# The chain of an attention head on later steps, its second exponential in two halves, and node scores in plain fp32

## What was changed

- A head's local scores move from lags 29 and 31 to 35 and 38, its first exponentials from 30 and 32 to 36 and 39. The second exponential, one instruction over both halves at lag 33, becomes two of half the size at 37 and 40. The weighted values move from 35 to 47, the total, the transpose and the product from 36, 38 and 39 to 48, 50 and 51.
- The transposes T0 and T1, which lay between q0 and q1, come behind d0. So q1, k0, k1 and d0 start on steps 32, 36, 40 and 43 (before: 40, 44, 48 and 52), T0 and T1 on 45 and 49 (before: 32 and 36). Job q0 stays on step 28.
- The transposed rows are written once, in fp32, by ScalarE (two buffers); the split into a high and a low part, with its VectorE subtraction, goes, and the node scores become four plain fp32 matmuls for a job in place of twelve with split operands. The last two batches keep the split.
- The maxima move from steps 18, 34, 50, 66 to 24, 40, 56, 72, the node scores from 42, 58, 74, 90 to 48, 64, 80, 96.

```diff
 JOBS = {
-    0: ["V0", "V1", "V2", "R3", "V3", "V4", "S0", "q0", "T0", "T1", "q1", "k0", "k1", "d0", "K0", "X0", "X1"],
-    1: ["O0", "O1", "O2", "O3", "X2", "X3", "R0", "q0", "T0", "T1", "q1", "k0", "k1", "d0", "R1", "R2"],
+    0: ["V0", "V1", "V2", "R3", "V3", "V4", "S0", "q0", "q1", "k0", "k1", "d0", "T0", "T1", "K0", "X0", "X1"],
+    1: ["O0", "O1", "O2", "O3", "X2", "X3", "R0", "q0", "q1", "k0", "k1", "d0", "T0", "T1", "R1", "R2"],
 }
 START = {
-    0: [0, 4, 8, 12, 16, 20, 24, 28, 32, 36, 40, 44, 48, 52, 53, 57, 61],
-    1: [0, 4, 8, 12, 16, 20, 24, 28, 32, 36, 40, 44, 48, 52, 53, 61],
+    0: [0, 4, 8, 12, 16, 20, 24, 28, 32, 36, 40, 43, 45, 49, 53, 57, 61],
+    1: [0, 4, 8, 12, 16, 20, 24, 28, 32, 36, 40, 43, 45, 49, 53, 61],
 }
...
-LAST_NODES = (42, 58)
-LAST_TREE, LAST_PLACE, LAST_SCATTER, EARLY_SCATTERS = 0, 7, 25, 6
-MAX_AT = (18, 34, 50, 66)
+LAST_NODES = (48, 64)
+LAST_TREE, LAST_PLACE, LAST_SCATTER, EARLY_SCATTERS = 2, 7, 25, 6
+MAX_AT = (24, 40, 56, 72)
...
-WIN_LAGS = (29, 31)
-EXP_LAGS, EXP2_LAG = (30, 32), 33
-PV_LAG, TOTAL_LAG, TURN_LAG, ATT_LAG = 35, 36, 38, 39
+WIN_LAGS = (35, 38)
+EXP_LAGS, EXP2_LAGS = (36, 39), (37, 40)
+PV_LAG, TOTAL_LAG, TURN_LAG, ATT_LAG = 47, 48, 50, 51
...
                     for c in (0, 1):
-                        ins = three(p_node[:, 48 * t:48 * t + 48], rt_hi[:, c, cols], rt_lo[:, c, cols],
-                                    node_hi[:, c, :], node_lo[:, c, :], c == 0, c == 1)
+                        ins = nc.tensor.matmul(p_node[:, 48 * t:48 * t + 48], rows_t[i % 2][:, c, cols],
+                                               node_t[:, c, :], start=c == 0, stop=c == 1)
...
-                pe.wait_ge(s_ww, k + 1)
+                pe.wait_ge(s_ww, 2 * k + 2)
...
                 elif kind == "R":
-                    wait(act, s_rn, 4 * (b - 2 + g) + i)
-                    nc.scalar.activation(rt_hi[:], p_job[:].rearrange("p (c n) -> p c n", c=2),
-                                         ACT.Copy).then_inc(s_jact, 1)
+                    wait(act, s_rn, 4 * (b - 2 + g) + i - 1)
+                    nc.scalar.activation(rows_t[i % 2][:], p_job[:].rearrange("p (c n) -> p c n", c=2),
+                                         ACT.Copy).then_inc(s_jdone, 1)
...
-                    for w, o, h in late(b, g, s, EXP2_LAG):
-                        second_exponential(GH * w + h, h)
+                        for w, o, h in late(b, g, s, EXP2_LAGS[half]):
+                            second_exponential(GH * w + h, h, half)
...
-            def second_exponential(k, h):
-
-                act.wait_ge(s_e1, 2 * k + 2)
-                weights = w_win[:, h % 2, :, 0:WIN]
+            def second_exponential(k, h, half):
+
+                act.wait_ge(s_e1, 2 * k + half + 1)
+                weights = w_win[:, h % 2, NBLK // 2 * half:NBLK // 2 * half + NBLK // 2, 0:WIN]
                 nc.scalar.activation(weights, weights, ACT.Exp).then_inc(s_ww, 1)
...
-                elif kind == "R":
-                    nc.vector.tensor_tensor(rt_lo[:], p_job[:].rearrange("p (c n) -> p c n", c=2),
-                                            rt_hi[:].bitcast(F32), ALU.subtract).then_inc(s_jdone, 1)
```

More of the change, by code:

```diff
@@ L55 @@
 JOBS = {
-    0: ["V0", "V1", "V2", "R3", "V3", "V4", "S0", "q0", "T0", "T1", "q1", "k0", "k1", "d0", "K0", "X0", "X1"],
-    1: ["O0", "O1", "O2", "O3", "X2", "X3", "R0", "q0", "T0", "T1", "q1", "k0", "k1", "d0", "R1", "R2"],
+    0: ["V0", "V1", "V2", "R3", "V3", "V4", "S0", "q0", "q1", "k0", "k1", "d0", "T0", "T1", "K0", "X0", "X1"],
+    1: ["O0", "O1", "O2", "O3", "X2", "X3", "R0", "q0", "q1", "k0", "k1", "d0", "T0", "T1", "R1", "R2"],
 }
 START = {
-    0: [0, 4, 8, 12, 16, 20, 24, 28, 32, 36, 40, 44, 48, 52, 53, 57, 61],
-    1: [0, 4, 8, 12, 16, 20, 24, 28, 32, 36, 40, 44, 48, 52, 53, 61],
+    0: [0, 4, 8, 12, 16, 20, 24, 28, 32, 36, 40, 43, 45, 49, 53, 57, 61],
+    1: [0, 4, 8, 12, 16, 20, 24, 28, 32, 36, 40, 43, 45, 49, 53, 61],
 }
 LAST_JOBS = {
-    (B - 1, 1): (["O0", "O1", "O2", "O3", "R0", "R1", "T0", "T1", "R2", "R3"], [0, 4, 8, 12, 24, 28, 32, 36, 40, 44]),
+    (B - 1, 1): (["O0", "O1", "O2", "O3", "R0", "R1", "R2", "R3", "T0", "T1"], [0, 4, 8, 12, 29, 33, 37, 41, 45, 49]),
     (B, 0): (["K0"], [4]),
 }
-LAST_NODES = (42, 58)
-LAST_TREE, LAST_PLACE, LAST_SCATTER, EARLY_SCATTERS = 0, 7, 25, 6
-MAX_AT = (18, 34, 50, 66)
+LAST_NODES = (48, 64)
+LAST_TREE, LAST_PLACE, LAST_SCATTER, EARLY_SCATTERS = 2, 7, 25, 6
+MAX_AT = (24, 40, 56, 72)
 PROJ = "qkd"
-WIN_LAGS = (29, 31)
-EXP_LAGS, EXP2_LAG = (30, 32), 33
-PV_LAG, TOTAL_LAG, TURN_LAG, ATT_LAG = 35, 36, 38, 39
+WIN_LAGS = (35, 38)
+EXP_LAGS, EXP2_LAGS = (36, 39), (37, 40)
+PV_LAG, TOTAL_LAG, TURN_LAG, ATT_LAG = 47, 48, 50, 51
 VALUES_AT = (24, 45)
@@ L83 @@
 SPREAD_AT, NORM_FIRST = 18, 20
-NODES_AT = (42, 58, 74, 90)
-TREE_AT, PLACE_AT, SCATTER_AT, SCATTER_EVERY = 27, 56, 74, 4
+NODES_AT = (48, 64, 80, 96)
+TREE_AT, PLACE_AT, SCATTER_AT, SCATTER_EVERY = 34, 56, 74, 4
 PLACE_STEPS = [0, 1, 2, 13, 14, 15, 17, 65, 66, 67]
@@ L116, in starts_at, with splits_before @@
     return START[g] if b < B else []
+def splits_before(b, g, j):
+    n = 0
+    for bb in range(-1, B + 2):
+        for gg in (0, 1):
+            for jj, name in enumerate(names_at(bb, gg)):
+                if (bb, gg, jj) >= (b, g, j):
+                    return n
+                plain = name[0] == "R" and (bb, gg) != (B - 1, 1)
+                if name[0] in SPLIT_JOBS and not plain and present(name, bb, gg):
+                    n += 1
+    return n
 def before(kinds, b, g, j):
@@ L271, in window_attention @@
         at_lo = sb("at_lo", [P, 2, S], F32R)
-        rt_hi = sb("rt_hi", [P, 2, 2 * P], F32R)
-        rt_lo = sb("rt_lo", [P, 2, 2 * P], F32R)
+        rows_t = [sb(f"rows_t{i}", [P, 2, 2 * P]) for i in (0, 1)]
         node_raw = above[0:NETS * NODE_PAD, 3, 0:C]
+        node_t = sb("node_t", [P, 2, NETS * NODE_PAD])
         node_hi = sb("node_hi", [P, 2, NETS * NODE_PAD], F32R)
@@ L390, in window_attention @@
         jobs_done = before(ALL_JOBS, B + 1, 1, 0)
-        hi_done = before(SPLIT_JOBS, B + 1, 1, 0)
+        hi_done = splits_before(B + 1, 1, 0)
         y_last = y[:, last % 2]
@@ L863, in job @@
                     wait(pe, s_jdone, before(ALL_JOBS, b, g, j))
-                    if j and names_at(b, g)[j - 1] == "k1":
-                        wait(pe, s_kdiff, before("k", b, g, j) // 2)
+                    if j and names_at(b, g)[j - 1] == "d0":
+                        wait(pe, s_kdiff, before("d", b, g, j))
                     if kind == "T":
@@ L927, in unit @@
                     ins.then_inc(s_nt, 1)
-                    pe.wait_ge(s_nlo, 1)
+                    pe.wait_ge(s_nlo, 2)
                 for s in range(STEPS):
@@ L1231, in job @@
                 elif kind in SPLIT_JOBS:
-                    dve.wait_ge(s_jact, before(SPLIT_JOBS, b, g, j) + 1)
+                    dve.wait_ge(s_jact, splits_before(b, g, j) + 1)
                 else:
@@ L1238, in job @@
                                             ALU.subtract).then_inc(s_jdone, 1)
-                if kind == "R" and b == B - 1 and g == 1:
+                if kind == "R":
                     nc.vector.tensor_tensor(four(xt_lo, i), p_job[:].rearrange("p (c n) -> p c n", c=2),
                                             four(xt_hi, i).bitcast(F32), ALU.subtract).then_inc(s_jdone, 1)
-                elif kind == "R":
-                    nc.vector.tensor_tensor(rt_lo[:], p_job[:].rearrange("p (c n) -> p c n", c=2),
-                                            rt_hi[:].bitcast(F32), ALU.subtract).then_inc(s_jdone, 1)
                 if kind == "K":
@@ L1302, in nodes_low @@
                 dve.wait_ge(s_nhi, 1)
+                nc.vector.tensor_copy(node_t[:].rearrange("p c n -> p (c n)"), p_raw).then_inc(s_nlo, 1)
                 nc.vector.tensor_tensor(node_lo[:].rearrange("p c n -> p (c n)"), p_raw,
@@ L1489, in unit @@
                     for j, kind, i in jobs(b, g, s, 2):
-                        if kind not in "VS":
+                        if kind not in "VS" and (kind != "R" or (b == B - 1 and g == 1)):
                             job(b, g, j, kind, i)
```

## The computation

```python
def _L0_attn_ref(x, Wq, Wk, Wv, Wo):
    ...
    q = split_heads(x @ Wq)
    k = split_heads(x @ Wk)
    v = split_heads(x @ Wv)
    scores = jnp.einsum('bhqd,bhkd->bhqk', q, k) / math.sqrt(dh)
    scores = jnp.exp(scores - jnp.max(scores, axis=-1, keepdims=True))
    ...
    mask = (d <= half - 1) & (d >= -half)
    scores = jnp.where(mask, scores, 0.0)
    weights = jax.nn.softmax(scores, axis=-1)
    out = jnp.einsum('bhqk,bhkd->bhqd', weights, v)
    out = out.transpose(0, 2, 1, 3).reshape(B, S, H * dh)
    return out @ Wo

def _fff(x, node_w, node_b, w1, b1, w2, b2):
    ...
    for _ in range(DEPTH):
        pw = node_w[cur]
        score = jnp.einsum('nd,nd->n', xf, pw) + node_b[cur]
        cur = 2 * cur + 1 + (score >= 0).astype(jnp.int32)
    leaf = cur - N_NODES
    ...

x = _layernorm(x + _L0_attn_ref(x, Wq, Wk, Wv, Wo), axis=-1)
x = _layernorm(x + _L0_ffn_ref(x, ...), axis=-1)
```

## Where the time went without the edit

| | |
|---|---|
| median of 3 runs | 2134.66 us |
| profiled execution | 2131.9 us, span 2130.0 us |
| busy share of the span | PE 86%, PEld 64%, DVE 76%, ACT 63%, POOL 42% |
| 500 to 700 us: busy of 200 us | PE 180.74, DVE 167.40, ACT 153.16, POOL 108.44 |
| 700 to 900 us: busy of 200 us | PE 184.01, DVE 175.62, ACT 155.37, POOL 102.82 |
| 1220 to 1240 us (heads that are left after the last step): PE busy of 20 us | 11.48 |

### Its profile

One profiled execution on the slowest core, in us unless ns is written; L12 is line 12 of the kernel. 1 busy time (PEld: TensorE's weight loads), 2 busy tenths in 40 slices (PEclk: granted clock), 3 DMA queues, 4 the chain that ended last, 5 costly groups with the idle time before them and its releaser, 6 DMA issues. The chain is left out here.

```text
span 2130.0 us, 49579 instructions
## 1 busy us (share of the span) xinstructions
PE 1840.9 (86%) x16400; PEld 1353.6 (64%) x16400; DVE 1616.6 (76%) x4394; ACT 1331.9 (63%) x2515; POOL 896.1 (42%) x1338
## 2 busy tenths in 40 slices
PE   3989999989899898998998862877889599999997
PEld 2545556546556565565565552777788489999997
DVE  2787897987888988978978844786978277777775
ACT  2788787777778777777877713665766144444432
POOL 4323332553555456455545565000030755555511
PEclk9999999999999999999999955999999799999999
DMA  5442535435446435445454364969786333333311
GB/s 207 119 116 71 163 101 158 110 120 164 113 130 190 143 99 165 145 111 162 126 161 112 108 179 147 314 214 311 243 266 211 102 90 97 95 96 94 93 40 38
DMA packets 207317, 304.84 MB, mean 143 GB/s; under 512 B 48429, under 2 KB 108890, under 8 KB 207066
## 3 DMA queue, kind: packets, MB, share of 16 engines
q1 hardware_dynamic: 157322, 195.73, 31.3%
q0 software_dynamic: 29440, 68.98, 11.1%
q10 hardware_dynamic: 20304, 36.97, 4.8%
HBM read 104.16 MB, written 115.87 MB: 103 GB/s over the span
## 5 line engine op out<-in xcount | busy, mean ns | idle before, releaser
L1475 DVE CUSTOM_DVE_ANT_0 above<-p_half,above 128x512 f32<-128x512 f32 x1024 | 683.3, 680 | 138.8 <-ACT above L1156 98.3
L1156 ACT ACTIVATE above<-p_diff 128x512 f32<-128x512 f32 x1024 | 596.3, 604 | 206.0 <-PE p_diff L1032 193.7
L1032 PE MATMUL p_diff<-d_stack,q_stack 96*128 96x512 bf16 x1024 | 406.0, 399 | 36.3 <-DMA d_stack<-d_parts 29.1
L1036 PE MATMUL p_half<-k_stack,q_stack 96*128 96x512 bf16 x1024 | 402.4, 396 | 35.2 <-DVE row_max L1475 34.3
L1797 POOL DMA_INDIRECT raw<-sorted_y,slot x192 | 202.3, 1054 | 351.2 <-DMA sorted_y<-y_tile 296.1
L208 POOL DMA_INDIRECT sorted_x<-y,slot x192 | 198.7, 1035 | 89.9 <-issue 52.9
L2044 ACT ACTIVATE pt_hi<-p_one 128x512 fp32r<-128x512 f32 x128 | 69.5, 595 | 245.2 <-PE p_one L1920 245.2
L1177 ACT ACTIVATE w_win<-p_win 128x512 f32<-128x512 f32 x256 | 154.2, 602 | 51.2 <-PE p_win L1057 47.7
L1032 PEld LDWEIGHTS p_diff<-d_stack,q_stack 96*128 96x128 bf16 x1024 | 99.9, 99 | 127.1 <-ACT above L1156 50.5
L1036 PEld LDWEIGHTS p_half<-k_stack,q_stack 96*128 96x128 bf16 x1024 | 102.4, 101 | 110.4 <-DVE row_max L1475 95.3
L1832 PE MATMUL p_out<-val_hi,pt_hi 128*128 128x256 f32 x512 | 152.0, 297 | 8.5 <-DVE val_lo L2113 7.9
(11 more groups left out here) (281 smaller groups left out, 4977.6 us busy)
## 6 DMA issues: line engine op xcount, KB each, us to landing
sorted_x<-zeros SPq DMA_DIRECT2D x141, 256.0 KB, 3.0
x_tile<-sorted_x SPq DMA_DIRECT2D x141, 256.0 KB, 4.1
sorted_y<-y_tile ACTq DMA_DIRECT2D x141, 256.0 KB, 3.5
q_stack<-q_parts SPq DMA_DIRECT2D x256, 96.0 KB, 2.4
k_stack<-k_parts SPq DMA_DIRECT2D x256, 96.0 KB, 2.4
d_stack<-d_parts SPq DMA_DIRECT2D x256, 48.0 KB, 2.0
v_win<-v_tiles POOLq DMA_DIRECT2D x16, 544.0 KB, 5.2
v_win<-v_tiles POOLq DMA_DIRECT2D x32, 272.0 KB, 6.0
```

The lines of the kernel that those rows point to most:

```text
L1032: nc.tensor.matmul(p_diff[s % 2][:], qs, d_stack[0:SPLIT_ROWS, h, :], start=True, stop=True).then_inc(s_diff, 1)
L1036: nc.tensor.matmul(p_half[s % 3][:], qs, k_stack[0:SPLIT_ROWS, h, HALO + S // 2:HALO + S], start=True, stop=True).then_inc(s_half, 1)
L1156: nc.scalar.activation(above[:, s % 4], p_diff[s % 2][:], ACT.Relu).then_inc(s_above, 1)
L1475: nc.vector.tensor_tensor_reduce(out=above[:, s % 4], in0=p_half[s % 3][:], in1=above[:, s % 4], scale=1.0, scalar=-3.0e38, op0=ALU.add, o ...
```

## A guess before measuring

TensorE was taken as the fullest engine in the units (180.74 of 200 us), stopped by short waits. 70 + 6 - 55 made some 20 us slower, less a little caught up: 2150 us, range 2110 to 2185 us.

## Timing with the edit

New time over old: 1.0271, so slower.

The kernel after took 2193.01 us (median of 10 runs, 2189.58 to 2202.29) against 2136.2 us of the kernel before (10 runs, 2128.59 to 2143.74): a ratio of 1.0271, 95% interval 1.0249 to 1.0292. It is slower by 57 us; 2150 us were forecast, with 2110 to 2185 us as the range.

What follows compares the result with a forecast made beforehand.

Steps and rivals of the forecast that it cites:

- The price of the wait: At q0's write: behind the last head's late copies it comes 6 to 7 us late; 5 us in 14 units, 70 us.
- The gain in the units: In the 16 units: fewer TensorE waits, fewer node matmuls and shorter exponentials together gain 55 us.
- waits of 23.2 us in 400 us: TensorE's waits in the units that the change takes away, scaled from 400 us to about 1,100 us of units.
- 12 us for the node matmuls: TensorE in the units: fewer node matmuls give 12 us, counted within the 55 us gain.
- The waits of X for the ranks: X0 waited for K0's ranks, 10.4 us in 400 us; removed, since d0 ends nine steps earlier.
- of T for the attention: T0 waited for the last head's product, 6.4 us in six units; removed, with two steps to spare.
- The third: Local scores waited 6.4 us in 400 us for the exponential before them; relieved, as their halves lie further apart.
- The relief from the halved exponentials: In the units: some relief from shorter exponentials, within the 55 us gain, given no size of its own.
- The tail: Behind the last step: one more head's chain lies there, worth about 6 us lost.
- The rival: At q0: stall absorbs waits due anyway, costs 2 us a unit, gains whole, 2112 us; faster by over 0.5%: 0.28.

## Looking back

### Why the prediction was wrong

The way was right and the cause was the one named, but its price was put too low, and the time came out above the range.

The main cause: ScalarE's write of the query parts in job q0 waits until the eight heads of the running unit have been copied to the stacks, and the copy of a head waits for its local scores of the unit before. The change put the last head's local scores on step 30, where that write stands. With a second place for the query parts, so that the write waits for no copy, the changed kernel took 2070.95 us instead of 2193.01 us: the wait costs 122 us. Delaying only these copies in the kernel before cost 106 us, and that kernel already lost 12 us to the same wait: 118 us in all, so the price hardly depends on the rest of the change.

- **The price of the wait, 70 us forecast, 122 us measured: the step that failed.** The forecast took a write that comes 6 to 7 us late, let TensorE run ahead one or two steps, and charged 5 us in each of 14 units; it had no term for TensorE's clock. There were 15 such waits, 95.1 us of ScalarE's time, and each cost 8.1 us (122.1 by 15). Two parts were missing. First, nothing was saved by running ahead: with TensorE kept at work by added matmuls, so that the clock mostly stayed up, the wait still cost 95 us, 6.3 us each, as long as ScalarE's wait itself. The starts of ScalarE's Relus, one in each of the 1,024 steps, say the same: set against the kernel without the wait, those right behind the write fall back by 92 us in sum over the 15 waits. TensorE itself stood still for 5.4 us at most of the waits, yet the time lost is that of ScalarE's wait; that the lead is used up because all three engines start again together behind the wait is argued from the order of the steps and was not tried. Second, the lower clock: in the wait around 530 us of the changed kernel TensorE did nothing from about 527.6 to 533.0 us, the granted clock fell to 0.50 at about 531 us and came back at about 541 us. Filling the waits with 22 matmuls each kept it at 1.00 behind 13 of the 15 and gave back 27 us, 1.8 us a wait; the four runs of that kernel spread over 13 us, and by the starts of the Relus, which fall back further at steps 33 to 37 of a unit, this part is 31 us. The Trainium skill describes this in "TensorE: Matmul & The Clock Gate", section "HAM oscillation — how this bites in real kernels": waits for data let the clock gate close in each turn of a loop, and the stretch behind each wait runs at half the clock. The trace agrees, with 0.61 us in place of 0.38 us for a matmul behind the wait, though here TensorE waited for ScalarE, and only ScalarE for a transfer.
- **The gain in the units, 55 us forecast, 58 to 60 us measured.** With the query parts in two places in both kernels, the change made the kernel faster by 52.8 us (2123.73 to 2070.95 us). In this the tail, 5.6 us longer (next point), is counted already, so the units gain some 58 us; up to their last Relu the profiled executions differ by 59.9 us. The size was about right, but its parts were not. As the forecast named them they add up to 76 us (waits of 23.2 us in 400 us are 64 us in 1,100 us, and 12 us for the node matmuls), and the forecast took 55 us without saying which part it lowered. The waits of X for the ranks and of T for the attention went away as forecast, but were smaller than the scaled rows (15.1 and 13.9 us of TensorE's waits, down to nothing and 0.4 us; 29 and 18 us by the scaling). The third, local scores that wait for the exponential before them, held TensorE's matmuls for only 4.0 us in all units of the kernel before, where the scaling gives 18 us. The node matmuls of the 27 jobs took TensorE 31.3 us in place of 45.5 us, 14 us less where 12 us were forecast. Two things were not forecast. TensorE's waits for the copies to the stacks fell from 35.8 us to 12.3 us; q1, k0 and k1 start eight steps sooner and d0 nine, which is the likely reason, but it was not tried alone. And in the units the granted clock was at the lower level for 34 us in place of 72 us. Against them the wait for the maxima grew from 33.5 to 47.5 us. The relief from the halved exponentials was not measured apart.
- **The tail, 6 us forecast, 5.6 us found.** The last head's product ends 32.1 us after the last Relu of the units in place of 23.0 us, and the first matmul of the second part begins 94.6 us after it in place of 89.0 us. With a second place for the query parts in both kernels it is 96.8 us in place of 91.2 us, again 5.6 us. From the last Relu to the end the two kernels differ by 1.3 us (911.4 and 912.7 us), but only because the second part, from that first matmul on, took 818.2 us in the profile of the kernel after and 821.1 to 823.7 us in the five other profiles; in the other pair they differ by 6.2 us (914.2 and 920.4 us).
- **The rival, 2112 us if the wait only absorbed other waits, fell.** TensorE's waits for the maxima did not shrink with the wait (48.5 us with it and 47.5 us without), so that row absorbed nothing, and each wait cost 8.1 us and not 2 us.

In sum: 122 us lost to the wait, less 65 us for everything else (53 us from the change, 12 us that the kernel before already lost to the same wait), is the 57 us that were measured.

### What to carry to other kernels

When a chain is moved, look for the writes at the start of the next turn that wait for its readers: here a tile with one buffer turned a harmless move of seven steps into 15 waits, and a second buffer, in a tile that was free at that time, made the change 65 us faster than the kernel before instead of 57 us slower. Price a wait that stops several engines by the whole length of the wait, not by what one engine can run ahead, and add the stretch at the lower clock behind it where the trace shows one. A run that puts only the suspected wait into the old kernel, and one that takes only it out of the new one, settle such a question between them.

### What the hardware showed that was not expected

The clock's part is 1.8 to 2.0 us a wait (27 us by the runs, 31 us by the starts of the Relus), less than the wait around 530 us of the kernel after suggests. Behind that wait the same matmuls, from the first one to the next local scores, took 8.09 us (533.03 to 541.12 us), and with the wait filled by added matmuls 4.42 us (523.52 to 527.94 us): 3.7 us more at the lower clock. But TensorE worked at the lower clock for 8.2 us there, and for 5.8 us on average over the 15 waits (86 us in all), so at half the clock 2.9 us a wait could be lost if TensorE alone set the pace. What becomes of the rest, 0.9 to 1.1 us a wait, was not tried.

The clock also fell where TensorE did not stand still for long. In the kernel before, it went from 1.00 to 0.50 between 770 and 771 us, and in the 4 us ahead of that (766 to 770 us) TensorE was busy for 3.25 us and its matmuls stood still for 0.55 us at most at one time.

Useless work made the kernel faster: 330 added matmuls, which only overwrite one another, took 27 us off.
